# Two FiLM attention layers on one core: a rearranged opening, and the film rows in four column groups

## The diff under test

In the opening, the mask row is prepared on GpSimd, and for the later batches in step 5 there; the Newton steps of the first normalisation and half of its application move to VectorE, the permutation of the weights to ScalarE; TensorE runs products of ones (`keep_busy`) between its pieces. The q and k products wait for their weights one at a time, and group 0's copies for their own source. The condition is computed in steps 2 and 3. The film weights' loads (`embw`, `outb`) are issued behind group 2's copies. The opening reduces 20 maxima tiles rather than 24, four steps taking one more each, and the first batch's v products stand as four halves behind maxima 4, 6, 8 and 10. The film rows' four products, which accumulated in 4 rows of PSUM, go to four column groups of 32 rows each, and the turn that follows adds the groups by a product with `pick`.

```diff
...
+MASK_STEP = 5
+CONDITION_STEP = 2
+V_BEHIND = (4, 6, 8, 10)
...
-        emb_rows = sb("emb_rows", [B, 2, 2 * D], F32, late)
+        emb_rows = sb("emb_rows", [P, 2, 2 * D], F32, late)
...
-        cond_s = sb("cond_s", [P, B * EC], F32, late)
+        cond_s = sb("cond_s", [P, EC, M_HEAD], F32, late)
+        pick = sb("pick", [P, B], F32, late)
...
+        START_MAXIMA = HG * TT + 4
+
+        def maxima_at(b, k, place):
+
+
+            left = max(0, TT * LEAD - START_MAXIMA - k) if b == 0 else 0
+            more = 1 if left > 0 and place == TT - 1 else 0
+            n = M_COUNT * b + TT * (LEAD + k) + place - left
+            return [(i // M_COUNT, i % M_COUNT // TT, i % TT) for i in range(n, n + 1 + more) if i < B * M_COUNT]
...
+            sp.dma_start(mrow[:, :], mask_BxS_ff1[0:1, :]).then_inc(S["mrow_in"], 16)
             for i, v in enumerate((norm_w0, norm_b0, norm_w1, norm_b1)):
                 sp.dma_start(nrows[KC * i:KC * i + KC, :], v.rearrange("(c p) -> c p", p=P)).then_inc(norm_in, 16)
+            for i, v in enumerate((q_b0, k_b0, v_b0)):
+                sp.dma_start(brow[:, i, :], v.rearrange("(a n) -> a n", a=1)).then_inc(bias_in, 16)
...
                 sp.dma_start(wraw_late[:, i, :, :], w.rearrange("(c p) n -> p c n", p=P)).then_inc(w_late_in, 16)
-            for i, w in enumerate((emb_w0, emb_w1)):
-                sp.dma_start(embw[:, i, :, :], w.rearrange("(c p) n -> p c n", p=P)).then_inc(emb_in, 16)
-            for i, v in enumerate((out_b0, out_b1)):
-                sp.dma_start(outb[:, i, :], v.rearrange("(a n) -> a n", a=1).broadcast_to([P, D])).then_inc(outb_in, 16)
...

-                    sp.wait_ge(stack_set, 3 * g + 3)
+                    if g == 0:
+                        sp.wait_ge(first_rows_set, 2)
+                    sp.wait_ge(stack_set, 3 * g + 1)
...
                     sp.dma_start(words(ks[g][ROW_MASK + r:ROW_MASK + r + 1, :, :]),
                                  words(src[:, :]).unsqueeze(1).broadcast_to([1, HG, T])).then_inc(fill[g], 16)
                 for stack, i, order in ((qs[g], 0, (qk_hi, qk_hi, qk_lo, qk_lo)),
                                         (ks[g], 1, (qk_hi, qk_lo, qk_hi, qk_lo))):
-                    if at_start:
+                    if at_start and g > 0:

                         sp.wait_ge(S["qk_lo"], 2 * mc + i + 1)
                     for r, src in enumerate(order):
+                        if at_start and g == 0:
+                            sp.wait_ge(S["qk_hi" if src is qk_hi else "qk_lo"], i + 1)
                         sp.dma_start(words(stack[r:4 * DH:4, :, :]), words(src[part, i, mc, :]))\
                           .then_inc(fill[g], 16)
...
             for g in range(3):
                 fill_group(0, g, True)
-            shift_rows(0, 0)
+            for i, w in enumerate((emb_w0, emb_w1)):
+                sp.dma_start(embw[:, i, :, :], w.rearrange("(c p) n -> p c n", p=P)).then_inc(emb_in, 16)
+            for i, v in enumerate((out_b0, out_b1)):
+                sp.dma_start(outb[:, i, :], v.rearrange("(a n) -> a n", a=1).broadcast_to([P, D])).then_inc(outb_in, 16)
...
-            pool.memset(bias_two[:, :].bitcast(F32), 0.0).then_inc(zero_set, 1)
-            pool.memset(negmax[:, :, :], 0.0).then_inc(zero_set, 1)
+            pool.wait_ge(ident_set, 2)
...
+            def mask_row(b):
+
+                pool.wait_ge(S["mrow_in"], at("mrow_in", b, 16))
+                pool.tensor_scalar(mrow[:, :], mrow[:, :], -1.0, MASK_PENALTY, ALU.add, ALU.mult)\
+                   .then_inc(S["mrow_shift"], 1)
+                pool.wait_ge(S["mrow_shift"], at("mrow_shift", b, 1))
+                pool.tensor_copy(mrow_hi[:, :], mrow[:, :]).then_inc(S["mrow_hi"], 1)
+                pool.wait_ge(S["mrow_hi"], at("mrow_hi", b, 1))
+                pool.tensor_tensor(mrow_lo[:, :], mrow[:, :], mrow_hi[:, :].bitcast(F32), ALU.subtract)\
+                   .then_inc(S["mrow_lo"], 1)
...
+                if k == MASK_STEP and not last:
+                    mask_row(b + 1)
...
+            mask_row(0)
+            pool.wait_ge(S["mrow_lo"], 1)

             pool.wait_ge(ones_set, 3)
-            piece("ls_next", 0, 0)
-            pool.wait_ge(S["newton_next"], NEWTON)
-            stack_rows(0)
+            pool.wait_ge(z_dve, 2)
+            pool.memset(bias_two[:, :].bitcast(F32), 0.0).then_inc(zero_set, 1)
+            pool.memset(negmax[:, :, :], 0.0).then_inc(zero_set, 1)
+            pool.wait_ge(zero_set, 3)
...
+            pool.memset(qs[0][ROW_MASK:ROW_PAD, :, :].bitcast(F32), 1.0).then_inc(first_rows_set, 1)
+            pool.wait_ge(first_rows_set, 2)
...
+            def condition():
+                act.wait_ge(cols_set, 2)
+                act.activation(cond_t[:, :], cols[:, CD:CD + B * EC], ACT.Tanh, scale=0.5).then_inc(cond_set, 1)
+                act.activation(cond_h[:, :], cols[:, CD:CD + B * EC], ACT.Copy, scale=0.5).then_inc(cond_set, 1)
...
+                if first and k == CONDITION_STEP:
+                    condition()
...
+            def permute(w):
+
+                act.wait_ge((wqk_in, wk_in)[w], 16)
+                act.activation(wperm[:, w, :, :].rearrange("p c (g d h) -> p (c g) d h", g=G, d=DH),
+                               wraw[:, w, :, :].rearrange("p c (g h d) -> p (c g) d h", g=G, h=HG),
+                               ACT.Copy).then_inc(perm_set, 1)
+                act.wait_ge(perm_set, w + 1)
+
+            act.wait_ge(const_cols, 1)
+            act.activation(warm[:, :], zero_col[:, 0:1].broadcast_to([P, TT]), ACT.Copy)
+            permute(Q0)
             act.wait_ge(cols_set, 1)
-            for w in (Q0, K0):
-                act.wait_ge(perm_set, w + 1)
-                weight_hi(w)
+            weight_hi(Q0)
             piece("z_next", 0, 0)
-            piece("z_next", 1, 0)
+            permute(K0)
             piece("zt", 0, 0)
             piece("zt", 1, 0)
+            weight_hi(K0)
             act.wait_ge(bias_set, 2)
             for n in range(4):
                 piece("qk", n, 0)
+            act.wait_ge(S["zt_mm"], 2)
+            act.dma_start(x_in[:, :, :], tiles(x[1])).then_inc(S["x_in"], 16)
             act.wait_ge(wv_in, 16)
             weight_hi(V0)
-
-            act.wait_ge(cols_set, 2)
-            act.activation(cond_t[:, :], cols[:, CD:CD + B * EC], ACT.Tanh, scale=0.5).then_inc(cond_set, 1)
...
+            act.wait_ge(const_set, 2)
+            for n in range(2):
+                piece("v", n, 0)
+            for r, (src, ready) in enumerate(((crow_hi, "c_hi"), (crow_lo, "c_lo"))):
+                act.wait_ge(S[ready], 1)
+                dst = qs[0][ROW_MAX + r:ROW_MAX + r + 1, :, :]
+                act.dma_start(dst.bitcast(F32).rearrange("a h (t p) -> a (h t) p", p=P), src[:, :].bitcast(F32))\
+                   .then_inc(c_in[0], 16)

             batches(act, step, prepared, tail)
...
+            dve.memset(ks[0][ROW_MASK:ROWS_SHIFTED, :, :].bitcast(F32), 1.0).then_inc(first_rows_set, 1)
             for part in range(2):
                 statistics("next", 0, part, lambda i: dve.wait_ge(S["x_in"], 16))
-            statistics("next", 0, 2)
             dve.wait_ge(cols_mm, 1)
             dve.tensor_copy(cols[:, 0:8], y_ps[0][:, 0:8]).then_inc(cols_set, 1)
-            dve.wait_ge(wqk_in, 32)
-            for w in (Q0, K0):
-                dve.tensor_copy(wperm[:, w, :, :].rearrange("p c (g d h) -> p (c g) d h", g=G, d=DH),
-                                wraw[:, w, :, :].rearrange("p c (g h d) -> p (c g) d h", g=G, h=HG))\
-                   .then_inc(perm_set, 1)
-            dve.wait_ge(bias_in, 16 * 3)
-            for i in range(2):
-                dve.tensor_copy(bperm[:, i, :].rearrange("p (g d h) -> p g d h", g=G, d=DH),
-                                regroup(brow[:, i, :])).then_inc(perm_set, 1)
-
+            statistics("next", 0, 2)
+            dve.wait_ge(S["bn_next"], STATS)
+            newton_fused(dve, "next", "newton_next", 0)
+            dve.wait_ge(S["newton_next"], NEWTON)
+            for i in (2, 3):
+                dve.tensor_scalar(x_in[:, i, :], x_in[:, i, :], ln["next"]["y"][:, i:i + 1],
+                                  ln["next"]["shift"][:, i:i + 1], ALU.mult, ALU.add).then_inc(z_dve, 1)
...
                     dve.wait_ge(film_mm, n + 1)
-                    dve.tensor_copy(emb_rows[:, n, :], w_now[0:B, :]).then_inc(film_set, 1)
+                    dve.tensor_copy(emb_rows[:, n, :], w_now[:, :]).then_inc(film_set, 1)
...
-            def mask_row(b):
-
-                dve.wait_ge(S["mrow_in"], at("mrow_in", b, 16))
-                dve.tensor_scalar(mrow[:, :], mrow[:, :], -1.0, MASK_PENALTY, ALU.add, ALU.mult)\
...
-                    if not (last and k + LEAD >= H):
-                        maximum(b + (k + LEAD) // H, (k + LEAD) % H, place)
+                    for ahead in maxima_at(b, k, place):
+                        maximum(*ahead)
...
-                if k == 0:
```

(145 more changed lines are left out.)

## The program it belongs to

```python
def layer0(x, emb, src_mask, ...):
    xn = layer_norm(x, norm_w, norm_b)
    q = (xn @ q_w + q_b).reshape(Bx, Tx, H, -1)
    k = (xn @ k_w + k_b).reshape(Bx, Tx, H, -1)
    att = einsum('bnhl,bmhl->bnmh', q, k) + (1.0 - mask) * -1000000.0
    att = softmax(att, axis=2)
    v = ((xn @ v_w + v_b) * src_mask[:, :, None]).reshape(Bx, Tx, H, -1)
    y = einsum('bnmh,bmhl->bnhl', att, v).reshape(Bx, Tx, Dx)
    scale, shift = split((silu(emb) @ emb_w + emb_b)[:, None, :], 2, axis=2)
    h = layer_norm(y, sb_norm_w, sb_norm_b) * (1.0 + scale) + shift
    return x + silu(h) @ out_w + out_b
def layer1(x, emb, src_mask, ...):
    ...  # q softmax over features, k softmax over tokens
    y = einsum('bhtd,bhed->bhte', q, einsum('bhse,bhsd->bhed', k, v))
    ...  # film, silu and product as above
```

## The kernel as it stood

| | us |
|---|---|
| time, median of 3 runs (lowest to highest) | 483.17 (482.64 to 483.42) |
| the profiled execution's own time | 483.36 |
| span of the profiled execution | 481.6 |

### One profiled run, no edit

How to read it: one execution, slowest core, us unless ns; L and a number is a source line. 1 busy time by engine, 2 the same in 40 slices (tenths; PEclk the granted TensorE clock), 3 DMA queues, 4 the chain that set the end, 5 groups by cost and what they waited for, 6 DMA issues and landing times.

```text
span 481.6 us, 6546 instructions
## 1 busy us (share of the span) xinstructions
PE 425.6 (88%) x2122; PEld 256.4 (53%) x2122; DVE 342.4 (71%) x784; ACT 265.2 (55%) x494; POOL 97.3 (20%) x220
## 2 busy tenths in 40 slices
PE   3858989998988999969979999789989996989886
PEld 0623736333354666735537667446455762467665
DVE  5588778677886977756879877847877743187574
ACT  2400567544659566656586757475856676621412
POOL 6982010000025210022062300120432002211000
PEclk9855799999999999988999999979999998889999
DMA  7732400322140014020600040202300000120001
GB/s 224 247 126 87 133 3 1 100 81 90 46 155 2 1 43 138 3 88 1 213 31 2 1 153 27 89 4 93 106 3 1 1 2 2 44 65 1 0 2 44
DMA packets 22330, 29.58 MB, mean 61 GB/s; under 512 B 3404, under 2 KB 12436, under 8 KB 22296
## 3 DMA queue, kind: packets, MB, share of 16 engines
q1 hardware_dynamic: 21030, 28.11, 18.0%
q10 hardware_dynamic: 1074, 1.05, 0.6%
q0 software_dynamic: 192, 0.01, 0.0%
HBM read 9.75 MB, written 2.10 MB: 25 GB/s over the span
## 4 chain that ended last, share of the span: by engine, by line
PE 65%; DVE 17%; ACT 9%; issue 5%; POOL 3%; DMA 1%; DVEq 0%; ACTq 0%
PE w_ps L1111 16%; PE m_ps L1270 13%; PE y_ps L1298 12%; PE s_ps L1282 10%; DVE negmax L1021 5%; PE w_ps L1133 4%; DVE stats_last L756 3%; ACT zn L668 2%; ACT probs L696 2%; PE w_ps L1238 1%; PE w_ps L1230 1%; ACT k_sb L636 1%; ACT x_in L668 1%; PE m_ps L1111 1%; PE w_ps L1223 1%
## 5 line engine op out<-in xcount | busy, mean ns | idle before, releaser
L1021 DVE TENSOR_REDUCE negmax<-m_ps 128x1 f32<-128x512 f32 x256 | 170.3, 684 | 71.0 <-PE m_ps L1270 70.2
L696 ACT ACTIVATE probs<-s_ps 128x512 f32<-128x512 f32 x256 | 147.5, 597 | 117.4 <-PE s_ps L1282 116.6
L1270 PE MATMUL m_ps<-k_stack,q_stack 126*128 126x512 f32 x256 | 124.8, 497 | 13.6 <-DVE negmax L1021 10.1
L1282 PE MATMUL s_ps<-q_stack,k_stack 128*128 128x512 f32 x256 | 105.8, 418 | 3.1 <-ACT probs L696 3.1
L1270 PEld LDWEIGHTS m_ps<-k_stack,q_stack 126*128 126x128 f32 x256 | 51.9, 203 | 89.8 <-DVE negmax L1021 64.6
L1298 PE MATMUL y_ps<-probs,v_aug 128*32 128x512 f32 x512 | 72.3, 632 | 0.0
L1282 PEld LDWEIGHTS s_ps<-q_stack,k_stack 128*128 128x128 f32 x256 | 49.9, 196 | 15.9 <-ACT probs L696 9.3
L466 POOL TENSOR_TENSOR newton_last<-rstd_last 128x4 f32<-128x4 f32 x27 | 5.3, 198 | 244.3 <-DVE rstd_last L772 242.9
L1133 PE MATMUL w_ps<-ident,zn 128*128 128x128 f32 x88 | 20.4, 333 | 13.6 <-ACT zn L668 10.2
L1133 PEld LDWEIGHTS w_ps<-ident,zn 128*128 128x128 f32 x88 | 12.4, 158 | 22.2 <-issue 11.1
L1111 PE MATMUL w_ps<-w_hi,at_hi 128*128 128x256 f32 (+1 forms) x78 | 24.1, 323 | 0.0
(11 more groups left out here) (256 smaller groups left out, 669.2 us busy)
## 6 DMA issues: line engine op xcount, KB each, us to landing
q_stack<-qk_hi SPq DMA_DIRECT2D x32, 128.0 KB
q_stack<-qk_lo SPq DMA_DIRECT2D x32, 128.0 KB
k_stack<-qk_hi SPq DMA_DIRECT2D x32, 128.0 KB
k_stack<-qk_lo SPq DMA_DIRECT2D x32, 128.0 KB
x_res<-in_x SPq DMA_DIRECT2D x4, 512.0 KB, 3.7
out<-x_res SPq DMA_DIRECT2D x4, 512.0 KB, 3.0
x_in<-in_x SPq DMA_DIRECT2D x3, 512.0 KB, 3.9
embw<-in_L_cond_emb_w SPq DMA_DIRECT2D x1, 1024.0 KB, 7.9
```

What stands on the lines that cost most here:

```text
L696: act.activation(probs[:, k % 2, j, :], s_ps[j % 2][:, :], ACT.Exp).then_inc(S["exp"], 1)
L1021: dve.tensor_reduce(negmax[:, g % 2, TT * j + t:TT * j + t + 1], m_ps[M_BANK[TT * h + t]][:, :], AX.X, ALU.max, negate=True).then_inc(S["m ...
L1270: pe.matmul(m_ps[M_BANK[TT * h + t]][:, :], qs[g][0:ROWS_SCORE, j, P * t:P * t + P], ks[g][0:ROWS_SCORE, j, :], start=True, stop=True).the ...
L1282: pe.matmul(s_ps[j % 2][:, :], ks[g][0:ROWS_SHIFTED, j, P * c:P * c + P], qs[g][0:ROWS_SHIFTED, j, :], start=True, stop=True).then_inc(S[" ...
```

## A guess before measuring

TensorE was taken to bound nearly all of the span except the opening, a chain of short steps over all engines. 5.5 + 3.2 - 1 + 3.4 - 2 + 5 + 1.5 = 15.6 us off 483.2 gave 467.6, stated as 468 (461.5 to 474).

## Timing with the edit

Run time went down by 1.3%.

The changed kernel takes 478.50 us (474.39 to 481.91, 4 runs) against 483.08 us for the kernel before on the same chip; the ratio is 0.9874, with a 95% interval of 0.9843 to 0.9906, which is 6.1 us less (4.5 to 7.6). The ratio leaves out the run of 481.91 us, counted as slow because it lies more than 1.5% above the fastest; the median does not. The profiled execution took 477.14 us, its span is 475.4 us. The forecast was 468 us, with a range from 461.5 to 474.

What follows compares the result with a forecast made beforehand.

Steps and rivals of the forecast that it cites:

- largest doubt: Opening: the stacks' copies, issued one after another, may hold the first maxima back; no size given.
- first maxima come 5.5 us earlier: Opening: work leaving the chain or done earlier brings the first row maxima, near 30 us, about 5.5 us forward.
- Reducing 20 maxima tiles: Opening: 20 maxima instead of 24 take 3.2 us off; v's products placed between them cost 2 us.
- v's products 3.4: Steps 1 and 2: moving the v products out frees about 3.4 us of TensorE.
- the mask row 1.5 off: Mask rows of the next batches leave VectorE: 1.5 us less.
- four maxima tiles 1 on: Steps: the four maxima taken from the opening come back at about 1 us in all.
- The condition's columns: Opening: they leave its chain for the steps (cond_h 1.79 us), part of the 5.5 us.
- The film rows themselves: Two film rows of 3.53 us: 2.5 us less each, 5 us in all, with TensorE bounding that stretch.
- The rival named in the forecast: First steps: the clock stays at 0.50, adding 18 us, about 486 us; chance of ending slower 0.05.

## Looking back

### Why the prediction was wrong

The forecast was 15.6 us less, 468 us; 478.5 us were measured, 6.1 us less by the ratio. The direction was right and the size was not.

**The main cause is two loads that the change moved.** The weights of the film rows (2 MB) were issued at 36.1 us (8.3 before), and the second sequence's x (512 KB) at 18.7 us (47.2 before), each just ahead of smaller copies on which the chain hangs. The two rows with the first maxima took 5.0 and 5.7 us to land where they had taken 1.9, and TensorE had nothing to do from 43.2 to 46.2 us. With the film weights held back until those rows had landed, the kernel took 473.8 us, with x held back as well 471.2 us (ratios 0.9821 and 0.9769, against 0.9874 as changed). That is 0.0105 of 483.1, or 5.1 us by the ratios, of the 9.5 us by which the forecast was missed. This is the first step that failed: the forecast named the copies into the operands' stacks as its largest doubt, but gave neither them nor the copies of the maxima's rows a term, and the move of the two loads beside them counted as nothing. The Trainium skill says in "DMA: Bandwidth & Descriptors", section "Issuing engines are not separate DMA queues", that DMAs of all issuing engines run on the same 16 DMA engines; the trace agrees, since ScalarE's copies waited for SyncE's loads. In the section "Queues, rings and completion order" of that page the Trainium skill has each DMA engine take turns between its queues packet by packet. Here no packet of ScalarE's queue ran between its issue at 39.87 and 43.5 us, while 98 to 104% of the engines' time went to the queue of the weights; so for these copies the measurement shows waiting, not turns. Where they waited, ahead of the engines or in their queues, the trace does not tell.

**The opening, step by step.** The forecast was that the first maxima come 5.5 us earlier: 4.05 were measured, since the last copy of the first group took 4.9 us to land beside x's load; with x held back it was 5.87, so the chain of short steps was judged well. Reducing 20 maxima tiles ahead of the first scores instead of 24, with v's products between them, was put at 1.2 us less (3.2 off, 2 on); from the first maximum to the maxima's rows it is 13.6 instead of 15.5 us, 1.8 less. With the film weights held back, that stretch took 13.0 us without v's products and 13.5 with them, so they cost 0.6 us there, not 2: with them the granted clock was full for most of it, without them at half throughout. Four tiles more, with both loads held back, put the first scores 4.2 us later, not 3.2. Then the late copies took 3.1 us back. 6.7 us were forecast to the first scores, 2.75 came; with both loads held back the scores start 8.7 us earlier than in the kernel before.

**The first steps were forecast 3.9 us shorter** (v's products 3.4 and the mask row 1.5 off, four maxima tiles 1 on) **and came out the same length**, 23.95 for 23.91 us. The size of v's part is borne out: with v's products put back into them (and the film weights held back) the steps took 3.55 us more, though part of that may be the clock, which was then at half for 6.3 us behind the first scores instead of 2.2. The second step that failed is the sum of what comes in, which was priced by TensorE alone. The four tiles cost 2.0 us there, not 1 (with all 24 maxima back in the opening, both loads held, the steps took 21.1 instead of 23.1 us); the chain runs on VectorE without a break from 50.8 to 55.5 us. The condition's columns, counted as removed from the opening, came back here without a price, with 0.99 us of VectorE on the chain. And the clock was at half for 6.1 us behind the first scores; with the film weights held back, where TensorE did not stand idle for 3 us ahead of the scores, it was so for 2.2 us, and the steps took 0.8 us less. Some 1.3 us are not assigned.

**The film rows themselves came as forecast:** 3.53 to 0.99 us each, 5.07 us for both. The Trainium skill gives a speedup of up to 4× where the small dimension is at most 32, in "TensorEngine Tiling (Array Packing)", section "Overview"; the trace has 3.6×. What the forecast left out is the turn that adds the four groups: 16 passes in 1.68 us where 8 took 0.59, and behind it, in the changed kernel, a fall of the granted clock to half that cost another 1.7 us. With the film rows alone changed the turn took 1.68 us too, but the clock did not fall, so the 1.1 us belong to the turn and the 1.7 us do not to it alone.

**What stays open:** with the film rows alone changed the kernel took 480.6 us, 1.8 us less by the ratio, and with the opening alone 482.5 us, 0.2 us less (between 1.4 less and 1.0 more), while both together gave 6.1 us. At about 150 us the traces of the two parts are 3.7 and 3.1 us ahead of the kernel before. Why less than that shows in the time of each part is not known.

**The rival named in the forecast,** a clock that stays at half through the first steps, did not come: the clock was full again from 52.3 us (53.4 in the kernel before). It was at half for the first 6.1 us of the steps, and 0.8 us of that came back when the film weights were held back; the rival had 18.

### What to carry to other kernels

When a change moves a large load, ask which small transfers will be issued while it is in flight, and whether the chain waits for one: the load's own deadline says nothing about that. A load that is needed late can be released by the landing of the last small copy ahead of it; here that one wait was worth 2.6 us, and the opening's rearrangement, measured alone and without it, 0.2 us. Work that is taken off one stage is to be charged, at that stage's own price, where it is put down again: four reductions (2.0 us) and a small condition (1.0 us) took back most of what v's products had freed (3.55 us).

### What the runs showed of the hardware

Two 8 KB copies from one on-chip tile to another, on ScalarE's queue, took 5.0 and 5.7 us behind 2 MB of loads on SyncE's queue, 1.9 us without them, and their packets began only as the loads ended. The granted clock fell to half behind the same turn in the traces of the changed kernel and of the two variants that only held loads back, but not in those with the film rows alone, with v's products in the steps, or with all 24 maxima in the opening: a fall costs 1.7 us here, and whether it comes depends on more than the work just ahead of it. There is one trace of each kernel, so whether it belongs to the kernel or to the execution is not shown.
